# Other PSUM banks and another order of work in the attention stage of a macaron block

**Trace summary.** One profiled execution on the slowest core, in us unless ns is written; L12 is line 12 of the kernel. 1 busy time (PEld: TensorE's weight loads), 2 busy tenths in 40 slices (PEclk: granted clock), 3 DMA queues, 4 the chain that ended last, 5 costly groups with the idle time before them and its releaser, 6 DMA issues.

```text
span 437.0 us, 8002 instructions
## 1 busy us (share of the span) xinstructions
PE 398.4 (91%) x2234; PEld 315.5 (72%) x2234; DVE 282.9 (65%) x780; ACT 214.6 (49%) x607; POOL 167.9 (38%) x184
## 2 busy tenths in 40 slices
PE   5987999999999696976999999985999999999877
PEld 5676788888888584443658747853888888888765
DVE  5477488888888344787205703488578888888613
ACT  1320677775565805356622434042277776556650
POOL 7004655604666305621003002002575540766720
PEclk9995899999999998999899999989699999999989
DMA  7976395641222480000000010010132220222275
GB/s 249 400 259 217 98 330 190 184 168 48 99 88 95 156 274 16 1 1 0 0 1 0 0 48 1 0 50 0 57 103 84 77 72 0 99 84 98 98 270 224
DMA packets 19434, 46.32 MB, mean 106 GB/s; under 512 B 3648, under 2 KB 7872, under 8 KB 19392
## 3 DMA queue, kind: packets, MB, share of 16 engines
q1 hardware_dynamic: 13248, 29.03, 18.7%
q0 software_dynamic: 6144, 16.79, 12.0%
HBM read 34.27 MB, written 11.53 MB: 105 GB/s over the span
## 4 chain that ended last, share of the span: by engine, by line
PE 76%; DVE 11%; DMA 7%; issue 2%; ACT 2%; POOL 1%; SPq 0%; DVEq 0%; POOLq 0%; ACTq 0%
PE bank L573 25%; PE bank L587 13%; PE bank L704 6%; PE bank L711 6%; PE bank L655 5%; PE bank L553 3%; PE bank L582 3%; DMA arena<-y_rows 3%; PE bank L683 3%; PE bank L675 2%; PE bank L497 2%; DMA arena<-n_rows,x_row 2%; DVE arena L1144 1%; PE bank L467 1%; PE bank L488 1%
## 5 line engine op out<-in xcount | busy, mean ns | idle before, releaser
L573 PE MATMUL bank<-w_gu,arena 128*128 x504 | 131.5, 384 | 0.0
L573 PEld LDWEIGHTS bank<-w_gu,arena 128*128 128x128 f32 x504 | 86.8, 192 | 12.2 <-ACT arena L841 0.2
L418 POOL DMA_INDIRECT y_rows<-arena,y_row x64 | 62.5, 976 | 54.0 <-DVE arena L1230 47.6
L410 POOL DMA_INDIRECT arena<-n_rows,x_row x64 | 62.7, 980 | 44.7 <-PE bank L553 30.5
L587 PE MATMUL bank<-w_d,arena 128*128 x252 | 75.5, 381 | 0.0
L1206 DVE TENSOR_SCALAR arena<-bank 128x256 f32<-128x256 f32 x126 | 53.4, 424 | 28.1 <-PE bank L573 27.5
L1230 DVE SCALAR_TENSOR_TENSOR arena<-arena,again,bank 128x256 f32 x126 | 60.5, 480 | 16.6 <-issue 8.1
L841 ACT COPY arena<-arena 128x256 f32 x126 | 51.0, 405 | 16.2 <-ACT arena L827 16.0
L845 ACT COPY arena<-bank 128x128 f32<-128x128 f32 x126 | 33.5, 266 | 50.9 <-PE bank L582 50.9
L587 PEld LDWEIGHTS bank<-w_d,arena 128*128 128x128 f32 x252 | 47.1, 190 | 8.1 <-issue 2.0
L396 POOL TENSOR_TENSOR rstd<-var_eps,neg_half 128x4 f32<-128x4 f32 (+1 forms) x11 | 11.2, 1025 | 101.5 <-DVE var_eps L1040 77.9
(11 more groups left out here) (167 smaller groups left out, 511.1 us busy)
## 6 DMA issues: line engine op xcount, KB each, us to landing
w_gu<-in_wgu SPq DMA_DIRECT2D x16, 512.0 KB, 6.6
arena<-y_rows SPq DMA_DIRECT2D x16, 512.0 KB, 6.2
w_d<-in_wd SPq DMA_DIRECT2D x16, 256.0 KB, 7.0
n_rows<-n_tok SPq DMA_DIRECT2D x4, 512.0 KB, 6.1
w_sq<-in_wsq SPq DMA_DIRECT2D x5, 256.0 KB, 2.8
x_tok<-in_x SPq DMA_DIRECT2D x2, 512.0 KB, 4.0
arena<-n_rows,x_row POOLq DMA_INDIRECT x64, 2.9
w_key<-in_wkey SPq DMA_DIRECT2D x2, 512.0 KB, 3.9
```

The source lines that it names most:

```text
L410: nc.gpsimd.indirect_dma_start(out=xs[:, s % XRING, :], out_offset=None, in_=n_dram, in_offset=bass.IndirectOffsetOnAxis(ap=x_row[:, s:s + ...
L418: nc.gpsimd.indirect_dma_start(out=y_dram, out_offset=bass.IndirectOffsetOnAxis(ap=y_row[:, s:s + 1], axis=0), in_=y_all[:, s, :], in_offs ...
L573: mm = pe.matmul(bank[2 + u % 2][:, 0:2 * I], xsT[:, u % 2, k, :], w_gu[:, bass.ds(e, 1), k, :], start=(k == 0), stop=(k == KD - 1))
```

**Starting point.**

| | us |
|---|---|
| median of 3 (437.25 to 438.20) | 438.08 |
| the profiled execution, own time | 438.8 |
| its span | 437.0 |
| TensorE busy, whole span | 398.4 (91%) |
| VectorE / ScalarE / GpSimd busy | 282.9 / 214.6 / 167.9 |
| first key product, `key(0)`, from 213.02 | 13.73 |
| last of the second half's projections ends (`project(2, 1)`) | 204.20 |
| transposes of `turn(2)` end | 200.77 |

**Computes.**

```python
h = _layer_norm(x, ln1_g, ln1_b)
hh = _time_shift(h)
k = (h * tm_mk + hh * (1 - tm_mk)) @ Wk.T
v = (h * tm_mv + hh * (1 - tm_mv)) @ Wv.T
r = (h * tm_mr + hh * (1 - tm_mr)) @ Wr.T
wkv = _wkv_run(k, v, tm_first, tm_decay)
x = x + jax.nn.sigmoid(r) * wkv @ Wo.T
h = _layer_norm(x, ln2_g, ln2_b)
hh = _time_shift(h)
kk = (h * cm_mk + hh * (1 - cm_mk)) @ Wkey.T          # 256 -> 1024
kv = jax.nn.silu(kk) @ Wval.T                         # 1024 -> 256
sr = jax.nn.sigmoid((h * cm_mr + hh * (1 - cm_mr)) @ Wcr.T)
x = x + sr * kv
```

**Modification.** The output projection's first half goes to banks 4 and 5 instead of 2 and 3 (its second half stays in 2 and 3). The second half's first projection `project(0, 1)` no longer stands behind the wait for `z_added`. The first half's receptance product uses banks 2 and 3, and its wait is for `d_ready` (the exponents have been read from banks 2 and 3). The key product begins in banks 0 and 1 and waits for the second half's sigmoids only ahead of its third block, which is the first one in banks 6 and 7. On ScalarE `channel_mix(0)` stands ahead of `wkv_exps(1)`; on VectorE the mixes 6 and 7 stand ahead of `wkv_ratio(1)`. On GpSimd the wide addition waits for the normalisation of its half as well, in the first half also for the second half's gated products.

```diff
--- before.py
+++ after.py
@@ -65,8 +65,9 @@
 SUM_BANKS = (4, 5, 6, 7, 2, 3, 4, 5)
 ADDED = (PE_SUMS[0], (0, 2, 3, 4, 5, 6, 7))
 OUT_ORDER = (0, 2, 1, 3, 4, 5, 6, 7)
-KEY_BANKS = (6, 7, 0, 1)
+KEY_BANKS = (0, 1, 6, 7)
 SHARED_ORDER = (0, 2, 1, 3)
+OUTPUT_BANKS = (4, 2)
 NVEC = 10
 G1, B1, G2, B2, TMF, MK, MV, MR, CMK, CMR = range(NVEC)
 LOG1P_DEG = 11
@@ -445,6 +446,9 @@
                 inverse_root(4 + half, HT * half, HT * (half + 1)).then_inc(rstd_ready, 1)
 
                 pool.wait_ge(z_added, 2 * (half + 1))
+                pool.wait_ge(hn_ready, NT + HT * (half + 1))
+                if half == 0:
+                    pool.wait_ge(prod_ready, 2 * KD)
                 tiles = slice(HT * half, HT * (half + 1))
                 nc.gpsimd.tensor_tensor(x_tok[:, tiles, :], x_tok[:, tiles, :], n_tok[:, tiles, :], ALU.add).then_inc(xz_ready, 1)
             for n, (lo, hi) in enumerate(NORM_GROUPS[1]):
@@ -687,7 +691,7 @@
 
             def output_proj(half):
                 pe.wait_ge(prod_ready, KD * (half + 1))
-                rows_by(3, sig_r, 2, wo_done)
+                rows_by(3, sig_r, OUTPUT_BANKS[half], wo_done)
 
             def receptance(half, b0):
                 pe.wait_ge(mixed, KD * (6 + 2 * half + 1))
@@ -698,6 +702,9 @@
                 pe.wait_ge(mixed, KD * (6 + 2 * half + 2))
                 for b in range(KH):
                     n = half * KH + b
+                    if n == 2:
+
+                        pe.wait_ge(sigr_done, 2 * KD)
                     if b >= 4:
                         pe.wait_ge(kk_silu, n - 3)
                     for k in range(KD):
@@ -739,20 +746,21 @@
             turn(1)
             output_proj(0)
 
+            project(0, 1)
+
             pe.wait_ge(z_added, 2)
-            project(0, 1)
             project(1, 1)
             turn(2)
             project(2, 1)
 
+            pe.wait_ge(d_ready, 2 * KD)
+            receptance(0, 2)
+            key(0)
+
+            pe.wait_ge(sr_done, 2)
+            output_proj(1)
+
             pe.wait_ge(a_ready, 2 * KD)
-            receptance(0, 4)
-
-            pe.wait_ge(sigr_done, 2 * KD)
-            key(0)
-            output_proj(1)
-
-            pe.wait_ge(sr_done, 2)
             pe.wait_ge(kk_silu, KH)
             value(0, range(2), 4)
             turn(3)
@@ -985,10 +993,10 @@
             wkv_exps(0)
             sigmoid_r(0)
             time_mix(1)
+            channel_mix(0)
             wkv_exps(1)
-            channel_mix(0)
             sigmoid_r(1)
-            sigmoid_cr(0, 4)
+            sigmoid_cr(0, 2)
             key_silu(0)
             channel_mix(1)
             sigmoid_cr(1, 2)
@@ -1343,7 +1351,7 @@
                 for b in range(2 * half, 2 * half + 2):
                     dve.wait_ge(wo_done, b + 1)
                     zv = n_tok[:, 2 * b:2 * b + 2, :].rearrange("p t d -> p (t d)")
-                    nc.vector.tensor_tensor(zv, bank[2 + b % 2][:], zv, ALU.add).then_inc(z_added, 1)
+                    nc.vector.tensor_tensor(zv, bank[OUTPUT_BANKS[half] + b % 2][:], zv, ALU.add).then_inc(z_added, 1)
                 dve.wait_ge(z_added, 2 * half + 2)
                 statistics(n_tok, HT * half, HT * (half + 1))
                 variance(HT * half, HT * (half + 1)).then_inc(var_ready, 1)
@@ -1395,9 +1403,9 @@
             dve.wait_ge(rstd_ready, 5)
             normalise(n_tok, hn, 0, 0, HT, 0, hn_ready)
             wkv_exponent(1)
-            wkv_ratio(1)
             mix(6, CMR, xc[:, 0], 0)
             mix(7, CMK, xc[:, 1], 0)
+            wkv_ratio(1)
             wkv_gate(1)
             add_output(1)
             dve.wait_ge(rstd_ready, 6)
```

**After the run.** The edit saved 1.6% of the run time.

The changed kernel takes 430.86 us (median of 4, 429.98 to 432.01) against 438.14 for the kernel before, beside which it ran. The ratio is 0.9841, with a 95% interval of 0.9804 to 0.9879: 5.3 to 8.6 us less.

What follows compares the result with a forecast made beforehand. The prediction took TensorE to be bound by waits for other engines between 191 and 213 us, and by its own work around that. 4.5 + 1.8 = 6.3 us off 438.1 gave 431.8 us, range 430.0 to 434.2.

Steps and rivals of the forecast that it cites:

- The second half's first projection starts 1.4 us earlier: TensorE's second-half projections: with the output in banks 4 and 5, start about 191.3 instead of 192.76, after 1.43 us idling.
- GpSimd's addition moved away: First half's normalisation: 3.40 us beside the addition against 1.39 alone; transposes end about 199.2 instead of 200.8.
- The copy of the transposed rows no longer stands behind the exponentials: ScalarE's copy: at 199.3 instead of 203.86, so the receptance product starts at 203.1 instead of 207.64, 4.5 us.
- The lower clock after the idle time cost 1.8 us: First half's receptance product: nearly without a gap it runs at 3.6 us instead of 5.38, 1.8 us more gained.
- The strongest way to a slower kernel: Key product's third block: later sigmoids hold it up, clock falls to 1.2 GHz, 442 us; chance of slower 0.02.
- Everything from the key product on shifts whole: From the key product, expected about 206.7, to the end: bound by TensorE as before, so the 6.3 us are kept.
- The sum: Whole kernel: 4.5 for the earlier receptance product plus 1.8 for its clock, 6.3 us, giving 431.8 us.

Runs made afterwards that it cites:

- the 3.12 us case: Changed kernel with ScalarE's second exponentials put back ahead of the copy and VectorE's ratio ahead of the two mixes: 435.92 us against 438.58, ratio 0.9946.

**Why the prediction was right, and which step was incomplete.**

The main cause of the 7.3 us: TensorE reaches the first half's key product 6.48 us earlier (21.18 us instead of 27.66, counted from the start of `turn(1)`, the last transposes ahead of the change). 4.79 us of it is the earlier start of the receptance product. 1.69 us is its duration, 3.69 us for 5.38, because it no longer runs at a lowered clock. The steps of the prediction stand in italics, with what came of them:

- *The second half's first projection starts 1.4 us earlier, once its wait for the added output is gone.* It does, by 1.43 us. With that wait put back alone in the changed kernel the key product came 1.71 us later, and the kernel took 433.1 us beside 438.0 for the kernel before.
- *GpSimd's addition moved away lets the normalisation take 1.4 us for 3.4, and the transposes end 1.6 us earlier.* They end 1.70 us earlier and the normalisation takes 1.38 us. For all of it both edits are needed: with the wait for the added output back the transposes start as late as before; with GpSimd's addition back at its old place they start 0.8 us later than in the changed kernel, and the key product 1.17 us.
- *The copy of the transposed rows no longer stands behind the exponentials, so the receptance product starts 4.5 us earlier.* It starts 4.79 us earlier. The step was incomplete in its reason. It put all the delay of the copy down to its place behind the exponentials. In fact these exponentials were themselves late, since they need the exponent, which VectorE computes after the normalisation that GpSimd held up. With only the old order of ScalarE and VectorE put back, the copy started 2.79 us later than in the changed kernel, but still 2.01 us earlier than in the kernel before. So along the path, 2.0 us come with the earlier exponent and 2.8 us with the order. The exponent starts as early with the early projection as without it, so the 2.0 us are GpSimd's addition; no run moved that addition alone in the kernel before. Of the 2.8 us, 1.7 need the early projection: with its wait put back the copy started 15.41 us after `turn(1)`, against 13.70 in the changed kernel and 16.49 with the old order. The shares depend on what else is in place: with the new order there, the old place of the addition cost 1.17 us and not 2.0.
- The banks are a condition, not a gain of their own, and the prediction didn't price this. The new order alone, with the old banks, took 440.6 us against 438.6: the receptance product then waits in banks 4 and 5 for the ratio, which comes after the exponentials. In banks 2 and 3 it needs only the exponents to have been read.
- *The lower clock after the idle time cost 1.8 us.* It cost 1.69. With TensorE's 3.4 us of idle time in the kernel before filled by small products and nothing else changed, the same product started at the same time and took 3.69 us at a granted clock of 1.00, and the key product came 1.68 us earlier (the kernel took 437.5 us against 438.6, an interval that just includes no change). The Trainium skill, in "TensorE: Matmul & The Clock Gate", section "What's actually happening", says that "the default state is throttled, and activity releases the throttle"; by that rule, the traces agree: 0.68 on average while the product ran behind the idle time, between the levels of 1.2 and 2.4 GHz, and 1.00 where the idle time was filled.
- *The strongest way to a slower kernel, later sigmoids that hold up the key product's third block, did not come.* The second half's sigmoids ended at 207.08. The third block, a quarter of 13.73 us into the key product, was due at 208.06: a margin of 1.0 us, where 0.9 was forecast. The key product took 13.73 us in both kernels. The moved wait is itself a condition: the sigmoids ended 2.45 us after the key product had started (at 204.63), so with the wait at its old place, ahead of the whole product, TensorE would have stood for about that long. This is an estimate from these two times; no run put the wait back.
- *Everything from the key product on shifts whole.* It does but for 0.39 us.

The sum was 6.3 us for 6.48 traced, and 431.8 us for 430.86 measured. The traces account for 6.48 less 0.39, 6.1 us, of the 7.3 us between the medians; the other 1.2 us are within the uncertainty of the ratio (5.3 to 8.6 us). The start of `turn(1)` alone, behind code that never changed, moved by up to 3.3 us between traces.

The contention on GpSimd's side: beside GpSimd's two-input addition of 128 x 1024 the normalisation of four tiles on VectorE took 3.40 us, and 1.38 without it. The Trainium skill, in "GPSIMD Engine Reference", section "8. Key points", says that GpSimd shares its SBUF interfaces with VectorE and contends with VectorE's instructions in a two-port mode or with two SBUF inputs. The trace agrees that there is contention; in which mode the normalisation runs no trace shows. Not every GpSimd instruction does this: its one-input normalisation of 128 x 256 (L443 in the changed kernel) runs beside the same kind of VectorE normalisation from 178.39 us on, and that one takes 1.46 us. Whether the number of inputs, the size or the order of starting makes the difference isn't shown: there VectorE had begun 0.29 us earlier, while ahead of the 3.40 us GpSimd began 0.06 us earlier.

**What to carry to other kernels.**

When TensorE waits, follow the last operand back through every engine: here a GpSimd addition whose result wasn't needed yet held up a normalisation, that held up exponentials, and these held up an unrelated copy on ScalarE. An order change on one engine can need a change of banks on another before it is worth anything, so ask for each reordered product what frees its bank. And a wait that a reordering makes late should stand ahead of the first block that needs it: here ahead of the key product's third. Look at the granted clock behind an idle stretch of TensorE, as the slower product there is part of its price: behind 3.44 us of idle time it took 1.69 us more, behind 3.12 us in one trace nothing.

**What the runs showed of the hardware that was not expected.**

VectorE isn't slowed by GpSimd's two-input addition of 128 x 1024 in proportion. With the addition back at its old place in the changed kernel, one tile's normalisation lasted until 0.15 us after the addition's end (2.43 us for about 0.35, a quarter of 1.38), and the other three ran at full speed (0.97 us). The second half of the kernel before shows the same total, 3.41 us from 234.13 on beside the second addition, and 1.39 us in the changed kernel.

Small differences in TensorE's idle time went with large ones in the product behind it. After 3.12 us without work the receptance product still ran at 1.00 (3.69 us), after 3.44 us it took 5.38 us at 0.68, and after 3.98 us 6.66 us at 0.55. Each of these is one trace, and whether the 3.12 us case always escapes was not shown. The key product that followed took 13.73 us in every one of them. The profiles also show when the clock fell. In the kernel before it was still 1.00 over the 3.4 us without work, so that it fell at their end or in the product:

```profile
204.20:207.60 3.40, 0.00 (x1) 0.00 (x0) 2.31 (x5) 3.37 (x6) 0.00 (x0) 1.00 0.00 0
```

With the order alone it was 0.90 over the 3.95 us ahead of the product, so there it fell before the product began.
